# A graph-attention kernel on one core: the third weight product of a pair of tiles as seven block products

### What does this kernel compute?

```python
def reference(x, adj, W_left, W_right, W_lin, b_lin, ln_a, ln_b):   # x: (128, 64, 768) f32, two layers of weights
    h = jnp.maximum(_layernorm(x, axis=-1), 0.0)
    for l in range(2):
        m_left = jnp.einsum('bsh,oh->bso', h, W_left[l])
        m_right = jnp.einsum('bsh,oh->bso', h, W_right[l])
        u_left = jnp.einsum('bih,bjh->bij', h, m_left) / temper
        u_right = jnp.einsum('bih,bjh->bij', h, m_right) / temper
        u = u_left * adj_tri + u_left * diag_mask + u_right * jnp.swapaxes(adj_tri, 1, 2)
        delta_exp_u = jnp.exp(u) * adj
        attention = delta_exp_u / (jnp.sum(delta_exp_u, axis=2, keepdims=True) + 1e-10)
        h_lin = jnp.einsum('bsh,oh->bso', h, W_lin[l]) + b_lin[l]      # the "third product"
        ctx = jnp.matmul(attention, h_lin)
        h = jax.nn.relu(_layer_norm(ctx, ln_a[l], ln_b[l]))
    return x + h
```

### What does the change do?

Tiles are taken in pairs. A pair's 256 x 768 rows and the 768 x 768 weights are cut into 2 x 2 blocks, and the product is put together from seven block products of nine matmuls each (steps HP), not eight. The sums of weight blocks are made once per layer, and the sums of row blocks by GpSimd (SA) and split (SY, SX, SL) in the M phase. Partial sums stay in four banks for each pair, are copied out by ScalarE where a later product is added onto them (HK), added by VectorE (HA) and then split into high and low parts as before (HH, HL). The rows of the four tiles have four slots and are turned in place, mostly in the M phase before (TX). The second layer's left and right weights are split in six of the first layer's iterations (EL, YH, YL), two blocks in each. CE of tile 0 now follows the H phase, and the context of tile 1 (C) is in the M phase.

```diff
--- before.py
+++ after.py
+PRODUCTS = ((0, 2), (0, 5), (0, 1), (0, 3), (0, 6), (1, 2), (0, 7), (1, 4), (0, 4), (1, 5), (1, 1), (1, 3), (1, 6),
+            (1, 7))
+SUMS_H = ((0, "d+b"), (0, "c+b"), (0, "t+b"), (1, "d+b"), (1, "c+b"), (1, "t+b"), (1, "e+b"))
+COPIES = ((0, 5), (0, 1), (0, 6), (1, 4), (1, 5), (1, 1), (1, 6))
...
+def h_phase_steps(turns=(), has_next=True, norm=False, early=False):
+    def only(flag, *some):
+        return list(some) if flag else []
+    first = [("TX", t, 1) for t in turns] + only(early, ("EL",))
+    products = [("HP", 0, 2), ("HP", 0, 5), ("HK", 0, 5), ("S", 5), ("UC", 0), ("U", 0), ("HP", 0, 1), ("UC", 1),
+                ("HK", 0, 1), ("HA", 0, "d+b"), ("HH", 0, 11), ("HP", 0, 3), *only(has_next, ("T", 0)), *only(early, ("YH", 0)),
+                ("U", 1), ("EX",), ("HP", 0, 6), ("HK", 0, 6), ("HA", 0, "c+b"), ("HL", 0, 11), ("HH", 0, 12), ("EM",), ("EP",),
+                *only(early, ("YL", 0), ("YH", 1), ("YL", 1)), ("HL", 0, 12), *only(has_next, ("adj",), ("TL", 0)),
+                *only(norm, ("XL",)), ("HP", 1, 2), ("HP", 0, 7), ("HA", 0, "t+b"), ("HH", 0, 22), ("HL", 0, 22),
+                ("HP", 1, 4), ("HK", 1, 4), *only(has_next, ("T", 3), ("TL", 3)), ("HP", 0, 4), ("ET",), ("HH", 0, 21),
+                ("HL", 0, 21), *only(has_next, ("T", 1), ("TL", 1)), ("HP", 1, 5), ("HK", 1, 5), ("HP", 1, 1),
+                ("HK", 1, 1), ("HA", 1, "d+b"), ("HH", 1, 11), ("HL", 1, 11), *only(has_next, ("T", 2), ("TL", 2)), ("HP", 1, 3),
+                ("HP", 1, 6), ("HK", 1, 6), ("HA", 1, "c+b"), ("HH", 1, 12), ("HL", 1, 12), ("C", 0), ("HP", 1, 7),
+                ("HA", 1, "t+b"), ("HA", 1, "e+b"), ("HH", 1, 22), ("HL", 1, 22), ("HH", 1, 21), ("HL", 1, 21)]
+    return first + products
...
+def iteration_steps(turns, kind, early=False):
+    if kind == "last":
+        return h_phase_steps((), False) + [("C", 1), ("CE", 0), ("C", 2), ("CE", 1), ("F", 0), ("C", 3), ("CE", 2),
+                                           ("F", 1), ("CE", 3), ("F", 2), ("F", 3)]
+    norm = kind == "norm"
+    extra = {0: [("C", 1), ("SY", 0), ("SX", 0), ("SA", 1), ("CE", 1), ("SL", 0)],
+             1: [("A",), ("F", 0), ("SY", 1), ("SX", 1)], 2: [], 3: [("C", 2), ("CE", 2)], 4: [("F", 1)], 5: [],
+             6: [("C", 3), ("CE", 3)], 7: [("F", 2)], 8: [("F", 3)], 9: [], 10: [], 11: []}
+    more = {1: [("SL", 1)]}
+    if norm:
+        more = {2: [("X", 0, 2), ("SL", 1)], 3: [("N", 0, 2)], 4: [("X", 1, 2)], 5: [("N", 1, 2), ("RL", 0)],
+                6: [("X", 2, 2)], 7: [("N", 2, 2), ("RL", 1)], 8: [("TX", 0, 2), ("X", 3, 2)],
+                9: [("N", 3, 2), ("RL", 2), ("TX", 1, 2), ("RL", 3)], 11: [("TX", 2, 2)]}
+    elif kind == "plain":
+        more = {1: [("SL", 1)], 3: [("RL", 0), ("RL", 1)], 5: [("RL", 2), ("RL", 3)], 6: [("TX", 0, 2)], 7: [("TX", 1, 2)],
+                9: [("TX", 2, 2)], 10: [("TX", 3, 2)]}
+    elif kind == "change":
+        more = {1: [("SL", 1), ("RES",)], 2: [("WL", 0)], 3: [("WL", 1)], 4: [("WT", 0), ("WB", 0)],
+                5: [("WA", 0), ("WT", 1)], 6: [("WC", 0), ("WL", 2), ("WB", 1)], 7: [("WA", 1)],
+                8: [("WC", 1), ("WT", 2), ("WB", 2)], 9: [("WA", 2), ("RL", 2), ("RL", 3)], 10: [("WC", 2)],
+                11: [("RL", 0), ("RL", 1)]}
+    for k in range(K_SIDES):
+        extra[k] = extra[k] + more.get(k, [])
+    return h_phase_steps(turns, True, norm, early) + [("SA", 0), ("CE", 0)] + m_phase_steps(extra)
...
+            (0, 1, False, iteration_steps(every, "norm")),
+            (*EARLY, True, iteration_steps((3,), "norm", True)),
+            (EARLY[1], half - 2, True, iteration_steps((3,), "norm")),
+            (half - 2, half - 1, False, iteration_steps((3,), "plain")),
+            (half - 1, half, False, iteration_steps((), "change")),
+            (half, half + 1, False, iteration_steps(every, "plain")),
+            (half + 1, groups - 2, True, iteration_steps((), "plain")),
+            (groups - 2, groups - 1, False, iteration_steps((), "next")),
+            (groups - 1, groups, False, iteration_steps((), "last"))]
...
+        wl = sb("wl", [P, 2, 7, HC, HALF], F32R)
+        hs = sb("hs", [P, 2, 2, 4, HC, P], F32R)
-        wt = sb("wt", [P, 2, KC, H], F32R)
-        rows = sb("rows", [P, 2, H], F32)
-        turned = sb("turned", [P, H], F32)
+        rows = sb("rows", [P, TILES, H], F32)
...
+        kept = side[:, 0:2, 8 * S:8 * S + HALF // 2]
+        kept_e = side[:, 0, 0:HALF]
+        kept_b = [side[:, p, 0:HALF] for p in range(2)]
...
+        banks = [{"d": pc[:, 0, 0:HALF], "c": pm[:, 0, 0:HALF], "b": pm[:, 1, 0:HALF], "e": pm[:, 1, 0:HALF]},
+                 {"d": pc[:, 1, 0:HALF], "c": pu[:, 2, 0:HALF], "b": pu[:, 1, 0:HALF], "e": pu[:, 0, 0:HALF]}]
+        bank_of = {1: "b", 2: "d", 3: "c", 4: "e", 5: "c", 6: "b", 7: "b"}
...
+                    if kind == "EL":
+                        for m in range(2):
+                            sp.wait_ge(n_stored[m], norm_count(N, 2 + m))
+                            sp.dma_start(side[:, 2 + m, :].rearrange("p (c n) -> p c n", c=KC),
+                                         sides[m][1, :, bass.ds((G - 1) * P, P)].rearrange("(c p) n -> p c n", p=P)
+                                         ).then_inc(y_loaded[m], 16)
+                    if kind == "YL":
+                        m = step[1]
+                        sp.wait_ge(y_split, 2 * (G - 1) + m + 1)
+                        sp.dma_start(sides_split[bass.ds((K_SIDES + 2 * (G - 1) + m) * P, P), :],
+                                     gt[:, m].rearrange("p a s n -> p (a s n)")[:, 0:2 * H].bitcast(F32)
+                                     ).then_inc(y_stored[m], 16)
...
+                    if kind == "SA":
+                        p = step[1]
+                        x1, x2 = rows[:, 2 * p, 0:HALF], rows[:, 2 * p, HALF:H]
+                        y1, y2 = rows[:, 2 * p + 1, 0:HALF], rows[:, 2 * p + 1, HALF:H]
+                        pool.wait_ge(ht_split, 4 * N + 3 + p)
+                        combine(y2, y1, y2, ALU.add, s_made)
+                        combine(y1, x1, y1, ALU.subtract, s_made)
+                        pool.wait_ge(s_made, 8 * N + 4 * p + 1)
+                        combine(x1, y2, x1, ALU.subtract, s_made)
+                        pool.wait_ge(s_made, 8 * N + 4 * p + 3)
+                        combine(x2, x2, x1, ALU.subtract, s_made)
+                    if kind == "SL":
+                        p = step[1]
+                        for i in range(2):
+                            pool.wait_ge(s_hi, 4 * N + 2 * p + i + 1)
+                            nc.gpsimd.tensor_tensor(hs_pair(p, 2 - 2 * i, LO), by_graph(rows[:, 2 * p + 1 - i, :]),
+                                                    hs_pair(p, 2 - 2 * i, HI).bitcast(F32), ALU.subtract
+                                                    ).then_inc(s_split, 1)
...
-                    elif kind == "H":
-                        t, half = step[1:]
-                        j = H_JOB + 2 * t + half
-                        pe.wait_ge(m_clear, M_JOBS * G + j - M_BANKS + 1 + M_BANKS)
+                    elif kind == "HP":
+                        p, m = step[1:]
+                        if m == 2:
+                            pe.wait_ge(c_clear, tile_count(G, 4, 2) + C_BANKS)
+                        elif m == 5 or (p, m) == (0, 1):
+                            pe.wait_ge(s_split, 4 * G + 2 * p + 2)
+                            if p == 0:
+                                pe.wait_ge(m_clear, M_JOBS * N + M_BANKS - (1 if m == 5 else 0))
+                            else:
+                                pe.wait_ge(u_joined, pair_count(G, 2, 2))
+                        elif (p, m) == (1, 4):
+                            pe.wait_ge(u_joined, pair_count(G, 1, 2))
+                        elif m == 3:
+                            pe.wait_ge(h_copy, copy_count(G, p, 5))
+                        elif m == 6:
+                            pe.wait_ge(h_copy, copy_count(G, p, 1))
+                        elif m == 7:
+                            pe.wait_ge(h_copy, copy_count(G, p, 6))
+                        elif (p, m) == (0, 4):
+                            pe.wait_ge(h_add, sum_count(G, 0, "t+b"))
+                        opens = m in (1, 2, 5) or (p, m) == (1, 4)
                         n = 0
-                        for kc in range(KC):
+                        for c in range(HC):
                             for a, b in PASSES:
                                 last = nc.tensor.matmul(
-                                    pm[:, j % M_BANKS, 0:HALF], ht[:, kc, t, a, :],
-                                    wt[:, b, kc, half * HALF:(half + 1) * HALF],
-                                    start=(n == 0), stop=(n == 3 * KC - 1))
+                                    banks[p][bank_of[m]], operand(p, m, a, c), wl[:, b, W_TERM[m], c, :],
```

(173 more changed lines are left out.)

353 lines of the change are left out of this document (163 added, 190 removed), and 5 rows, old and new, of the table extra.

### Where does the old version spend its time?

How to read it: one execution, slowest core, us unless ns; L and a number is a source line. 1 busy time by engine, 2 the same in 40 slices (tenths; PEclk the granted TensorE clock), 3 DMA queues, 4 the chain that set the end, 5 groups by cost and what they waited for, 6 DMA issues and landing times.

```text
span 2789.0 us, 40988 instructions
## 1 busy us (share of the span) xinstructions
PE 2718.3 (97%) x13900; PEld 2436.1 (87%) x13900; DVE 1634.2 (59%) x3386; ACT 712.6 (26%) x1178; POOL 175.1 (6%) x244
## 2 busy tenths in 40 slices
PE   8899999999999999999979999999999999999997
PEld 7788888898899888888868988899988899988897
DVE  3565666565666555656545555656555656555655
ACT  4232222332222332232222221222221222211222
POOL 5000000000000000000030000000000000000000
PEclk9999999999999999999999999999999999999999
DMA  9667656677666676667566566555556555556553
GB/s 275 169 186 224 200 162 173 189 217 214 179 179 182 181 224 206 177 169 198 174 183 170 164 184 200 166 163 168 157 186 203 159 164 167 159 188 203 154 153 102
DMA packets 616650, 506.85 MB, mean 182 GB/s; under 512 B 507808, under 2 KB 526240, under 8 KB 616608
## 3 DMA queue, kind: packets, MB, share of 16 engines
q10 hardware_dynamic: 69248, 287.34, 33.3%
q1 hardware_dynamic: 547360, 218.96, 30.0%
HBM read 407.11 MB, written 94.90 MB: 180 GB/s over the span
## 4 chain that ended last, share of the span: by engine, by line
PE 86%; DMA 5%; DVE 4%; SPq 2%; issue 1%; ACT 1%; POOL 1%; ACTq 0%; DVEq 0%
PE pm L662 49%; PE pm L735 27%; PE pu L723 5%; PE pc L758 3%; DMA rows<-h_dram 3%; SPq L427 2%; PE pu L758 1%; DMA side<-in_x_dram 1%; DMA side<-in_L_gnn_W_lin_dram 1%; DVE side L1041 1%; DVE side L1031 1%; DMA h_dram<-side 1%; POOL wr L630 0%; ACT gt L826 0%; ACT side L861 0%
## 5 line engine op out<-in xcount | busy, mean ns | idle before, releaser
L662 PE MATMUL pm<-ht,wr 128*128 128x512 f32 (+1 forms) x6930 | 1615.7, 391 | 33.5 <-DVE gt L888 29.8
L662 PEld LDWEIGHTS pm<-ht,wr 128*128 128x128 f32 x6930 | 1296.3, 189 | 297.3 <-DVE gt L888 31.7
L735 PE MATMUL pm<-wt,ht 128*128 128x384 f32 x4608 | 819.4, 335 | 17.3 <-DVE hl L888 9.9
L735 PEld LDWEIGHTS pm<-wt,ht 128*128 128x128 f32 x4608 | 799.4, 188 | 19.8 <-DVE hl L888 11.4
L888 DVE TENSOR_TENSOR gt<-pm,gt 128x512 fp32r<-128x512 f32 x384 | 265.4, 691 | 633.6 <-ACT gt L826 632.4
L826 ACT CAST gt<-pm 128x512 fp32r<-128x512 f32 x384 | 224.0, 583 | 1070.9 <-PE pm L662 1070.5
L840 ACT CAST hl<-pm 128x384 fp32r<-128x384 f32 x256 | 122.5, 478 | 433.8 <-PE pm L735 433.8
L723 PEld LDWEIGHTS pu<-gt,ht 128*128 128x128 f32 x1536 | 210.8, 195 | 9.6
L888 DVE TENSOR_TENSOR hl<-pm,hl 128x384 fp32r<-128x384 f32 x256 | 139.9, 550 | 129.6 <-ACT hl L840 128.2
L723 PE MATMUL pu<-gt,ht 128*128 128x256 f32 x1536 | 214.3, 282 | 0.0
L624 POOL TENSOR_TENSOR col<-col,powers 128x1 f32<-128x1 f32 x128 | 71.6, 560 | 1957.3 <-DVE col L1022 1903.0
(11 more groups left out here) (93 smaller groups left out, 983.9 us busy)
## 6 DMA issues: line engine op xcount, KB each, us to landing
wr<-sides_split_dram ACTq DMA_DIRECT2D x360, 768.0 KB, 5.1
side<-in_x_dram SPq DMA_DIRECT2D x126, 384.0 KB, 5.7
h_dram<-side SPq DMA_DIRECT2D x124, 384.0 KB, 5.3
rows<-h_dram SPq DMA_DIRECT2D x496, 96.0 KB, 3.2
out_dram<-side SPq DMA_DIRECT2D x62, 384.0 KB, 4.4
sides_split_dram<-wr SPq DMA_DIRECT2D x24, 768.0 KB, 5.0
mask<-in_adj_dram SPq DMA_DIRECT2D x32, 128.0 KB, 2.7
ebd<-us ACTq DMA_DIRECT2D x64, 64.0 KB, 2.2
```

What stands on the lines that cost most here:

```text
L662: last = nc.tensor.matmul(pm[:, k % M_BANKS, t0 * P:t1 * P], wr[:, k % RING, a, kc, :], ht[:, kc, t0:t1, b, :], start=(kc == 0 and n == 0) ...
L735: last = nc.tensor.matmul(pm[:, j % M_BANKS, 0:HALF], ht[:, kc, t, a, :], wt[:, b, kc, half * HALF:(half + 1) * HALF], start=(n == 0), sto ...
```

### How fast was the old version?

| what | value |
|---|---|
| time, median of 3 runs | 2787.89 us (2778.06 to 2797.07) |
| profiled execution, its own time | 2790.7 us |
| its span in the trace | 2789.0 us |
| TensorE matmul (PE) busy | 2718.3 us (97%) |
| TensorE weight loads (PEld) busy | 2436.1 us (87%) |
| VectorE (DVE) busy | 1634.2 us (59%) |
| ScalarE (ACT) busy | 712.6 us (26%) |
| GpSimd (POOL) busy | 175.1 us (6%) |
| granted TensorE clock, mean | 0.991 |

### What happened to the run time?

The edit cost 7.5% of the run time.

The kernel became slower: 2995.75 us (median of 4 runs, 2992.09 to 3002.34) against 2785.68 us before, a ratio of 1.0753 with a 95% interval of 1.071 to 1.0796. The forecast was 2757 us, within 2715 to 2800.

A forecast was written before the change was run, and what follows sets the result against it. TensorE, busy for 97% of the span, was taken to bound the kernel. 2788 - 102 (matmuls) + 80 (stalls) - 10 (change of layers) + 6 (last iteration) came near 2760, given as 2757 us, range 2715 to 2800.

The forecast's parts named there:

- 18 matmuls fewer in a group: Third product, H phase: 18 of 144 matmuls removed per group, 3.2 us, or 102 us over 32 groups, wholly on the path.
- the copies and sums between block products: H phase: seven ScalarE copies (about 0.48 us each) and seven VectorE sums (about 0.55 us each) added between the products.
- its term of 2.5 us of stalls in each group: H phase: waits between block products give back about 2.5 of the 3.2 us saved per group, 80 us in all.
- the wait before product 6: H phase: product 1's copy waits for the joined scores until 5.1 us, TensorE has work to 4.3; 0.8 to 1 us.
- 0.7 us less was forecast: Each group: of the 3.2 us saved by fewer matmuls, about 2.5 us come back as stalls.
- its strongest way to a slower kernel: Head of H phase: late-turned rows and VectorE's longer queue, 4.5 us stalls a group, near 2825 us; chance of slower 0.13.
- The sums of rows on GpSimd in the M phase, which has slack: M phase: the added sums of rows go to GpSimd, said to have slack; no cost was given.
- 1.1 us before product 7: H phase: product 7 stands behind the second pair's joining, the exponential and another copy; 1.1 us stall.
- 0.5 us before product 4: H phase: product 4 waits for a sum behind VectorE's other work; 0.5 us stall.
- 10 us back at the change of layers: Change of layers: TensorE idled 9 of 30 us in one stretch; splitting the sides early gives back some 10 us.
- 6 were forecast: End of the kernel: the last iteration, whose norms begin later, costs about 6 us.

### Why was the prediction wrong?

The prediction was 2757 us, a small gain; the kernel took 2996 us. Part of its frame was right: TensorE sets the time, 18 matmuls fewer in a group bring at most 3.2 us, and the copies and sums between block products give much of it back. The step that failed is its term of 2.5 us of stalls in each group. It counted waits between block products alone, left the M phase without any, and gave the wait before product 6 (the block product that stands behind the copy of product 1's bank and, through it, behind the joining of the scores) 0.8 to 1 us. In a first-layer group TensorE stood idle for 8.5 us instead, 3.4 of them at one place of the M phase and 3.9 before product 6, and it was also busy 4.9 us longer than in a second-layer group. A first-layer group came out some 11 us longer than before the change, where 0.7 us less was forecast.

**Main cause: waits for transfers, in VectorE's program order, in the first layer.** The prediction named rows that are turned late as its strongest way to a slower kernel, but at 4.5 us of stalls in a group (2825 us), and only at the head of the H phase. VectorE came to a tile of x, and to rows to be turned, before they had landed, and stood there with work behind it that TensorE needed: in one group 2.5 us for a tile of x, ahead of a low part, made 3.4 us of wait, and 5.6 us for the rows of tiles 2 and 3, ahead of the joining of the scores, made 3.9 us. VectorE had stood for transfers before the change too, 71.2 us for x and 71.4 us for rows in all, and TensorE then waited only 33.5 us before the sides of the M phase and 17.3 us before the third product. After the change VectorE stood 78.5 and 161.0 us, and TensorE 134.9 and 125.9 us. For x the waits grew little and cost far more, so the length of a wait does not give its price. (Some 30 us of the 134.9 are not of this kind; they are the second layer's masks, told below.) With the order alone changed, three moves took this out: turning tiles 2 and 3 in the middle of the H phase gave 37 us, the moments of tile 3 one step later 38 us more, and, with the masks moved as well, the moments of tile 2 one step later another 30 us: some 106 of the 210 us lost. A first-layer group that does not also split weights fell from 96 to about 85 us. Why the transfers came late is shown only in part. The change takes a tile of x every two steps of the M phase, mostly three before, and that taking two of the tiles one step later removed their waits fits this; the loads of rows took 6.3 us to land (median) where they had taken 3.2, and no run tells why.

**The clock made it dearer.** The prediction priced a wait at its own length. In a first-layer group the granted clock was 0.95, and TensorE was busy 4.9 us longer over the same matmuls than in a second-layer group at 1.00: behind the 3.4 us wait a side took 7.1 us instead of 4.3. When the waits were gone, a first-layer group ran at 1.00 and 82.15 us busy. TensorE: Matmul & The Clock Gate, of the Trainium skill, says in Part 1 that the clock gate sets the array's rate by how busy it has been recently; the rows agree, as the slow matmuls stand behind the long waits.

**"The sums of rows on GpSimd in the M phase, which has slack".** GpSimd had the slack; VectorE beside it had not. While GpSimd split the sums (8.5 us), two mask products took 1.6 and 2.1 us instead of 0.41, and TensorE waited 2.0 us in each second-layer group. Moving the masks out of that stretch, with nothing else changed, gave 27 us of the 210, and the products took 0.41 us again; how much of the 27 us is the contention, and how much the shorter way to the low part, is not separated. SBUF — State Buffer, of the Trainium skill, has the rule in "Who interferes with whom": a VectorE instruction with two SBUF inputs contends with a GpSimd instruction that reads SBUF, for ports that the page calls an exclusive lock. The trace agrees for the operations named; low parts with one input in PSUM kept their 0.69 us.

**The stalls between block products, where nothing else was late.** The prediction said 0.8 to 1 us before product 6, 1.1 us before product 7 (which waits for the copy of product 6), and 0.5 us before product 4. In the second layer the waits were 1.04 and 0.56 us, and none before product 4: 1.6 us in all, not 2.5. But the 18 matmuls that were taken away did not bring 3.2 us either: TensorE's busy time in a group fell by only 2.2 us (84.1 to 81.9). So the forecast gain of 0.7 us in an undisturbed group is near the 0.6 us that these two leave by luck: two misses cancel. Where the other 1.0 us of busy time went stays open; a product behind a wait takes 1.84 us where others take 1.73. With the contention's 2.0 us a second-layer group came out 1.4 us longer than before; with the masks moved it took 84.3 us, against 84.1 before. That the copy's wait for the joined scores alone makes the 1.04 us was not tested.

**The edges.** The prediction gave 10 us back at the change of layers. There was none: the group between the layers took 115 us, as before (114.3), since at the head of the next H phase VectorE stands 12.1 us at four turns, for rows whose loads the program issues behind the sums of the new weights, and TensorE waits 13.7 us once; the same at group 0 costs 13.9 us, and the stretch up to there grew by 11 us. The end grew by 4.7 us, where 6 were forecast.

**What stays open.** With all moves made the kernel is still 2.7% slower than before (2866.42 us). In the execution of it that was profiled, 2848.58 us and the fastest of five, 34 of the 58 us that are lost against the trace of the kernel before lie in the stretch of the first layer in which the second layer's weights are split: seven groups of 87 to 95 us, where the layer's others took about 85. There TensorE waits 2.5 to 5.2 us before product 7. The trace shows what ends that wait: ScalarE, too, stands in program order, 2.5 to 5.1 us for weights that have not landed, ahead of the exponential and of the copy that product 7 needs. No run moves this, so its worth is not shown. The 18 us between the profiled execution and the median stay unexplained.

### What carries over to other kernels?

An engine that works in program order must not be given a wait for a transfer ahead of something that the bottleneck needs; when steps are moved, ask of each wait for a transfer what stands behind it, and not only how long it is. A wait of 2.5 us for a tile of x cost TensorE 3.4 us here, with a low part behind it. Before work is put on GpSimd because it is idle, look at which VectorE operations with both operands in SBUF will run beside it. A product scheme that saves an eighth of a stage's matmuls needs evacuations that are already hidden at half the old spacing, and here they were not.

### What did the runs show of the hardware that was not expected?

Beside GpSimd's sums even an operation on a 128 x 1 column took 1.83 us instead of 0.15 (L1225), and one on 128 x 768 took 2.62 instead of 1.01 (L1221). So what VectorE loses does not go by the size of its own operation. And TensorE's busy time is not a constant of the work: the same 416 or 417 matmuls of a group cost 81.9, 82.2 and 86.8 us in three groups, at granted clocks of 1.00, 1.00 and 0.95.
